# A tenth looked-up field, paired groups, and a top layer held units by samples

### Which function is being tuned?

```python
dense_out = jnp.maximum(dense_x @ w1 + b1, 0.0) @ w2 + b2            # 13 -> 8 -> 64
emb = jax.vmap(lambda t, idx: t[idx], in_axes=(0, 1), out_axes=1)(tables, sparse_x)
interaction = jnp.concatenate([emb.reshape(emb.shape[0], -1), dense_out], axis=1)
logits = jnp.maximum(interaction @ tw1 + tb1, 0.0) @ tw2 + tb2       # 1728 -> 16 -> 1
return jax.nn.sigmoid(logits)
```

### What does the change do?

- Ten fields are looked up and sixteen gathered (256 gathers, 32 chunks).
- A phase takes two whole groups: one turn of the table, one projection with 256 columns in place of two with 128, one turn back, one difference, one split. A field is six phases and a short one. The differences start from a zeroed group, so that the first group has the same form.
- The hidden layer is held units by samples: the weights are the stationary operand, the turned rows move. A chunk's two fields go to the two halves of PE's columns (`hidden_ps` partitions 0 to 63 and 64 to 127); the two sides are summed at the end.
- The picked sum of fields 0 to 8 is added before the last two phases, the last field's is added by itself; chunks not taken by then are added in `held_ps`.
- The head is ReLU on ScalarE, a product with `tw2` on TensorE, and a sigmoid, in two halves of the columns, with one store.

```diff
-    LOOKED_UP = 9
+    SIDES = 2
+    LOOKED_UP = 10
-    TURNED = 5
+    TURNED = 4
+    PAIR = 2
+    PAIRED = WHOLE // PAIR
+    FIELD_PHASES = PAIRED + 1
+    PHASES = LOOKED_UP * FIELD_PHASES
-    TURNED_TABLES = 3
+    TURNED_TABLES = 2
...
+            def turn_table(m):
...
+                    turned = tableT[:, m % TURNED_TABLES, :].rearrange("p (d k i) -> p d k i", d=DBLKS, i=SUB)
+                    rows = table[:, s % 2, first:first + PAIR * GROUP_BLOCKS, :].rearrange("p q (r d i) -> p d (q r) i", r=RUN, d=DBLKS)
                 dve.transpose(turned, rows).then_inc(tableT_ready, 1)
...
+            def take(m):
+                i = m % FIELD_PHASES
+                if i < PAIRED:
+                    dve.wait_ge(projected, m + 1)
+                    dve.transpose(own[:, 1 + PAIR * i:1 + PAIR * (i + 1), :].rearrange("p g (r h) -> p (g r) h", r=RUN),
+                                  projected_ps[m % 2][:, 0:PAIR * P].rearrange("p (r j) -> p r j", r=PAIR * RUN)).then_inc(taken_out, 1)
...
+            def project(m):
...
+                    turned = tableT[:, m % TURNED_TABLES, :].rearrange("p (d g b n) -> p d b g n", d=DBLKS, g=PAIR, b=GROUP_BLOCKS)
                     for d in range(DBLKS):
                         for b in range(GROUP_BLOCKS):
-                            last = pe.matmul(projected_ps[j % 2][b * UNITS:(b + 1) * UNITS, 0:P],
-                                             w_bd[:, (GATHERED + s) * DBLKS + d, :], turned[:, d, b, :],
+                            last = pe.matmul(projected_ps[m % 2][b * UNITS:(b + 1) * UNITS, 0:PAIR * P],
+                                             w_bd[:, (GATHERED + s) * DBLKS + d, :], turned[:, d, b, :, :],
                                              start=d == 0, stop=d == DBLKS - 1)
...
+            def add_held(n):
...
+                for k, f in enumerate(PAIRS[pair]):
+                    for d in range(DBLKS):
+                        last = pe.matmul(held_ps[0:UNITS, 0:P], w_bd[:, f * DBLKS + d, :], embT[:, n % TURNED, d, k, :],
...
             def add_chunk(n):
...
-                for e, f in enumerate(PAIRS[pair]):
-                    for d in range(DBLKS):
-                        last = pe.matmul(hidden(tg), embT[:, n % TURNED, d, e, :], w_bd[:, f * DBLKS + d, :], start=False,
-                                         stop=n == len(CHUNKS) - 1 and f == GATHERED - 1 and d == DBLKS - 1)
+                for d in range(DBLKS):
+                    for k, f in enumerate(PAIRS[pair]):
+                        last = pe.matmul(hidden(k, slice(tg * P, (tg + 1) * P)), w_bd[:, f * DBLKS + d, :],
+                                         embT[:, n % TURNED, d, k, :], start=False, stop=False)
...
+            def add_picked_sum():
...
+                for n, q in enumerate(ORDER):
+                    last = pe.matmul(hidden(n % SIDES, slice(0, BANK)), add_h[:, q, :], picked_sum[:, q * BANK:(q + 1) * BANK],
+                                     start=False, stop=n == BANKS - 1)
...
             def add_picked(n):
...
+                pe.matmul(hidden(0, slice(0, BANK)), add_h[:, q, :], picked[:, q * BANK:(q + 1) * BANK],
+                          start=False, stop=n == BANKS - 1).then_inc(picked_added, 1)
...
+            def weigh(n):
+                pe.wait_ge(active_ready, n + 1)
+                pe.wait_ge(head_weights, fill(HEAD_WEIGHTS))
+                pe.matmul(logits_ps[n][0:QS, END_COLS[n]], tw2_bd[:, :], active[:, END_COLS[n]], start=True, stop=True)                  .then_inc(logits_ready, 1)
...
+            for m in range(PHASES):
+                i = m % FIELD_PHASES
+                if 0 < m < PHASES - LEAD:
+                    project(m + LEAD)
+                for n in waiting:
+                    add_chunk(n)
+                waiting = chunks_of_phase[m]
+                if m == SIDE_CLOSED:
+                    add_picked_sum()
+                if i == PAIRED:
+                    look_up_last(m)
+                else:
+                    look_up(first_step(m))
...
+                    look_up(first_step(m) + 1)
```

More of the change, by code:

```diff
@@ L76, in embedding_mlp_kernel @@
     assert GROUP_ROWS == 1024 and BLOCK == 512 and P < REST <= H * SUB
[L77 to L94, removed]
@@ L95, in embedding_mlp_kernel @@
-    assert taken == HELD[TURNED_BEFORE]
+    assert WHOLE == PAIRED * PAIR and GATHERED % SIDES == 0 and BLOCKS == WHOLE * GROUP_BLOCKS and T4 * SUB == P and LOOKED_UP >= 3
+    DENSE_PHASE = 2
+    SIDE_CLOSED = PHASES - 2
+    FIRST_PHASE, PHASE, LAST_PHASE, ADD, ISSUED, GATHER, LANDS = 13.5, 4.9, 1.9, 0.45, 4.3, 1.272, 4.3
+    chunks_of_phase, taken, time = [], 0, FIRST_PHASE
+    for m in range(PHASES):
+        s, i = divmod(m, FIELD_PHASES)
+        here = []
+        while taken < len(CHUNKS) and DENSE_PHASE + 3 < m < SIDE_CLOSED and 0 < i < PAIRED and                 len(here) < (2 if s == LOOKED_UP - 1 else 1):
+            tg, pair = CHUNKS[taken]
+            last_gather = (tg * T4 + T4 - 1) * GATHERED + PAIRS[pair][-1] + 1
+            if time < ISSUED + GATHER * last_gather + LANDS:
+                break
+            here.append(taken)
+            taken += 1
+        chunks_of_phase.append(here)
+        time += (PHASE if i < PAIRED else LAST_PHASE) + ADD * len(here)
@@ L97, in columns, with step_of, pairs, first_step @@
+    HELD = range(taken, len(CHUNKS))
+    HELD_TURNED = [HELD[0:2], HELD[2:TURNED]]
+    def step_of(whole):
+        return whole // WHOLE * GROUPS + whole % WHOLE
+    def pairs(m):
+        return m // FIELD_PHASES * PAIRED + min(m % FIELD_PHASES + 1, PAIRED)
+    def first_step(m):
+        return m // FIELD_PHASES * GROUPS + PAIR * (m % FIELD_PHASES)
     def columns(j):
         return j // GROUPS * WHOLE + min(j % GROUPS + 1, WHOLE)
-    def differences(j):
-        return columns(j) - j // GROUPS - 1
@@ L163, in embedding_mlp_kernel @@
         picked = sb("picked", [P, B])
+        denseT = picked[:, 0:TILES * SUB]
+        bottomT = picked[0:QS * H_BOT, TILES * SUB:2 * TILES * SUB]
         def of_digits(n):
@@ L188, in embedding_mlp_kernel @@
         table_end = sb("table_end", [P, 2, GROUP_BLOCKS * D])
[L189 to L192, removed]
+        tableT = sb("tableT", [P, TURNED_TABLES, PAIR * GROUP_BLOCKS * RUN * D])
+        own = sb("own", [P, 1 + WHOLE, P])
+        spread = own[:, WHOLE - 1:1 + WHOLE, :].rearrange("p g n -> p (g n)").bitcast(f16).rearrange("p (t j) -> p t j", j=SUB)
+        diff = sb("diff", [P, 2, PAIR * P])
+        parts = sb("parts", [P, PART_SLOTS, 2, PAIR * P], f32r)
         onehot = sb("onehot", [P, SLOTS, B], f32r)
         picked_sum = sb("picked_sum", [P, B])
-        logits = sb("logits", [P, QS, TGS])
-        result = sb("result", [P, QS * TGS])
+        dense_sb = picked_sum[:, 0:TILES * SUB].rearrange("p (t k) -> p t k", k=SUB)
+        second_side, both_sides, active = (picked_sum[0:UNITS, n * BANK:(n + 1) * BANK] for n in range(3))
+        result = picked_sum[0:QS, 3 * BANK:4 * BANK]
         hidden_ps = pb("hidden_ps")
-        last_ps = pb("last_ps")
+        dense_ps = pb("dense_ps")
         looked_ps = [pb(f"looked_ps{q}") for q in range(BANKS)]
         projected_ps = [pb(f"projected_ps{k}") for k in range(2)]
+        held_ps = projected_ps[(PHASES - 2) % 2]
+        logits_ps = [dense_ps, looked_ps[0]]
+        END_COLS = [slice(0, BANK // 2), slice(BANK // 2, BANK)]
         sparse_loaded = sem("sparse_loaded")
@@ L256, in embedding_mlp_kernel @@
         bottom_ready = sem("bottom_ready")
+        add_h_zeroed = sem("add_h_zeroed")
         add_h_ready = sem("add_h_ready")
-        others_ready = sem("others_ready")
+        tw2_zeroed = sem("tw2_zeroed")
+        own_zeroed = sem("own_zeroed")
+        second_closed = sem("second_closed")
+        second_taken = sem("second_taken")
+        picked_added = sem("picked_added")
+        held_summed = sem("held_summed")
+        sides_summed = sem("sides_summed")
+        active_ready = sem("active_ready")
         logits_ready = sem("logits_ready")
@@ L265, in embedding_mlp_kernel @@
         RUN_UP = 54
[L266 to L270, removed]
+        STORE_PHASE = 1
+        ROWS_PHASE = 2
+        SUM_PHASES = (0, 1)
+        LAST_COLUMNS_PHASE = 3
+        KEY_PHASES = (4, 5)
         DENSE_WEIGHTS = 4 + 4 + 4
+        HEAD_WEIGHTS = QS + 1
         def fill(n):
@@ L337, in _ @@
                              tw1_v[:, 0:GATHERED * DBLKS, :]).then_inc(weights_gathered, DMA)
[L338 to L341, removed]
+            sp.wait_ge(tw2_zeroed, 1)
+            for q in range(QS):
+                sp.dma_start(tw2_bd[q * H_TOP:(q + 1) * H_TOP, q:q + 1], tw2).then_inc(head_weights, DMA)
+            sp.dma_start(tb2_sb[:, :], tb2.rearrange("(p o) -> p o", p=1).to_broadcast([QS, 1])).then_inc(head_weights, DMA)
             for s in range(2, LOOKED_UP):
@@ L352, in _ @@
             load_ends(LOOKED_UP - 1)
[L353 to L357, removed]
+            sp.wait_ge(result_ready, 2)
```

(241 more changed lines are left out.)

115 lines of the change are left out of this document (37 added, 78 removed).

### What did one profiled run look like?

How to read it: one execution, slowest core, us unless ns; L and a number is a source line. 1 busy time by engine, 2 the same in 40 slices (tenths; PEclk the granted TensorE clock), 3 DMA queues, 4 the chain that set the end, 5 groups by cost and what they waited for, 6 DMA issues and landing times.

```text
span 363.8 us, 6281 instructions
## 1 busy us (share of the span) xinstructions
PE 347.9 (96%) x2216; PEld 256.4 (70%) x2216; DVE 257.9 (71%) x662; ACT 245.9 (68%) x245; POOL 267.8 (74%) x286
## 2 busy tenths in 40 slices
PE   6876899999999999999999999999999999999995
PEld 5554476677777777776777777777777777777795
DVE  7893657676886688668866886688668866874651
ACT  3963957985887588758875887588759775977000
POOL 7777777777777777777777777777777777777750
PEclk9999899999999999999999999999999999999955
DMA  7998958829942992399329932992389343233330
GB/s 210 139 333 187 233 106 247 243 26 202 327 50 25 250 302 25 26 240 308 28 27 259 289 29 25 271 278 27 26 262 288 28 57 27 25 27 28 25 24 2
DMA packets 63547, 50.34 MB, mean 138 GB/s; under 512 B 20380, under 2 KB 59164, under 8 KB 63516
## 3 DMA queue, kind: packets, MB, share of 16 engines
q1 hardware_dynamic: 50618, 40.30, 38.3%
q0 software_dynamic: 8704, 8.93, 23.0%
q10 hardware_dynamic: 4194, 0.70, 1.1%
HBM read 49.76 MB, written 0.16 MB: 137 GB/s over the span
## 4 chain that ended last, share of the span: by engine, by line
POOL 70%; issue 22%; PE 4%; DVE 2%; DMA 1%; POOLq 0%; ACT 0%; ACTq 0%
POOL emb L384 70%; PE last_ps L833 3%; PE hidden_ps L867 1%; DMA emb<-in_L_rec_tables,row_index 1%; PE last_ps L867 0%; POOLq L112 0%; DVE part_f L501 0%; DVE w_bd L491 0%; DVE embT L659 0%; DVE picked_sum L649 0%; DVE picked L643 0%; ACT result L472 0%; DVE table_end L492 0%; DVE logits L743 0%; DVE wrap L741 0%
## 5 line engine op out<-in xcount | busy, mean ns | idle before, releaser
L384 POOL DMA_INDIRECT emb<-in_L_rec_tables,row_index x272 | 264.4, 972 | 83.8 <-issue 82.6
L412 ACT ACTIVATE onehot<-key,bias 128x2048 fp32r<-128x2048 int16 (+1 forms) x111 | 216.7, 1954 | 46.3 <-PE looked_ps L810 40.1
L810 PE MATMUL looked_ps<-onehot,parts 128*128 128x512 f32 x864 | 230.8, 409 | 7.1 <-DVE parts L632 6.1
L810 PEld LDWEIGHTS looked_ps<-onehot,parts 128*128 128x128 f32 x864 | 153.7, 188 | 56.1 <-issue 18.8
L606 DVE STREAM_TRANSPOSE tableT<-table 128x512 f32<-128x512 f32 x108 | 75.8, 703 | 0.3
L792 PE MATMUL projected_ps<-tableT,w_bd 128*64 128x128 f32 x864 | 70.9, 285 | 1.1 <-DVE tableT L606 1.1
L792 PEld LDWEIGHTS projected_ps<-tableT,w_bd 128*64 128x64 f32 x864 | 45.0, 136 | 34.0 <-issue 26.0
L632 DVE TENSOR_TENSOR parts<-diff,parts 128x128 fp32r<-128x128 f32 x99 | 28.4, 287 | 35.0 <-ACT parts L439 34.5
L611 DVE STREAM_TRANSPOSE own<-projected_ps 128x128 f32<-128x128 f32 x108 | 32.2, 299 | 27.3 <-PE projected_ps L792 25.9
L439 ACT ACTIVATE parts<-diff 128x128 fp32r<-128x128 f32 x99 | 29.5, 298 | 22.4 <-DVE diff L617 21.3
L617 DVE TENSOR_TENSOR diff<-own 128x128 f32<-128x128 f32 x99 | 29.2, 295 | 3.1
(11 more groups left out here) (101 smaller groups left out, 94.2 us busy)
## 6 DMA issues: line engine op xcount, KB each, us to landing
table<-in_L_rec_tables SPq DMA_DIRECT2D x8, 3072.0 KB
h_bc<-digits_dram SPq DMA_DIRECT2D x9, 512.0 KB
emb<-in_L_rec_tables,row_index POOLq DMA_INDIRECT x272, 3.6
row_bc<-digits_dram SPq DMA_DIRECT2D x7, 512.0 KB
e_bc<-digits_dram SPq DMA_DIRECT2D x18, 128.0 KB
table<-in_L_rec_tables SPq DMA_DIRECT2D x1, 1536.0 KB
table<-in_L_rec_tables SPq DMA_DIRECT2D x1, 1024.0 KB, 7.4
table<-in_L_rec_tables SPq DMA_DIRECT2D x1, 512.0 KB
```

Source lines behind the costliest of these rows:

```text
L384: pool.indirect_dma_start(out=emb[:, tg % BUFFERS, f, t4 * D:(t4 + 1) * D], out_offset=None, in_=rows_v, in_offset=bass.IndirectOffsetOnAx ...
L412: act.activation(onehot[:, j % SLOTS, cols], key[:, s % 2, cols], ACT.Sigmoid, bias=bias[:, g:g + 1], scale=-STEEP).then_inc(made, 1)
L810: last = pe.matmul(looked_ps[q][:, :], parts[:, j % SLOTS, part, :], onehot[:, j % SLOTS, q * BANK:(q + 1) * BANK], start=g == 0 and part ...
```

### How long did it take before?

| | before |
|---|---|
| time, median of 3 (lowest to highest) | 367.22 us (366.74 to 367.32) |
| profiled execution: time / span | 365.66 us / 363.8 us |
| PE (TensorE matmul) busy | 347.9 us, 96% |
| DVE (VectorE) busy | 257.9 us, 71% |
| ACT (ScalarE) busy | 245.9 us, 68% |
| POOL (GpSimd) busy | 267.8 us, 74% |
| granted TensorE clock, mean | 0.97 of full speed; 0.5 in the last two of 40 slices |
| HBM read | 49.76 MB, 137 GB/s over the span |

### What happened to the run time?

The changed kernel takes 389.01 us (median of 4 runs, 387.89 to 390.44) against 367.09 us: 1.06 times as long, 95% interval 1.0555 to 1.0645. The span goes from 363.8 to 386.0 us.

A forecast was written before the change was run, and what follows sets the result against it. The prediction took TensorE to bound the kernel: look-ups end at 340.1 - 19 + 31 - 28 + 17 + 4 = 345 us, a 15 us tail makes 360, and 3.4 above the span gives 363 us, range 355 to 371.

The forecast's parts named there:

- I allow 2 for stalls: In the sum for the end of the whole-group look-ups (345 us): 2 us allowed for all stalls.
- The rival that was named: After each field, VectorE's bursts turn tables too late for the wider projection: 1 to 1.5 us a field, 373 us; slower 0.27.
- A phase: Mid-field on TensorE: sixteen look-up products plus a 0.95 us projection, 4.9 us a phase, about 2.1 us less a field.
- The chunks: Before the tail on TensorE: two fields side by side take 0.6 us a chunk, not 1.04; 28 us become 17.
- The tail from the last group's look-up: After the whole-group look-ups: 15 us left to the end, where 23.7 us followed before.
- The gathers: On the gather queue: one every 1.28 us, 16 fewer end them 20 us earlier, before the look-ups end.
- The whole: Entire kernel: look-ups end at 345 us, span 360 us instead of 363.8, time 363 us with 3.4 us above the span.

### Why was the prediction wrong?

**The main cause.** The changed kernel is 22 us slower because TensorE stands still for 2.0 us at nine field starts, behind columns that ScalarE could have made earlier, and behind four of these waits the granted clock falls to 0.71 to 0.78 in the 6 us around and behind the wait. With only those columns moved ahead of the high part on ScalarE, the kernel took 363.3 us in place of 389.0; with only VectorE's difference moved ahead of the picks, 363.0; with the columns moved further back, 417.1. So the order of two instructions on ScalarE costs 26 us and hides a gain of about 1%.

**The step that failed: "I allow 2 for stalls".** The forecast put all waiting at 2 us, without a row behind it, and the span grew by 24.7 us through it (386.0 against 361.3 with the columns first). It took its sum from TensorE's own durations and asked of the other engines only whether they had time enough. They had: ScalarE was busy 69% and VectorE 65%. The stall came from the order. ScalarE takes its instructions in turn, and between the columns of a field's first and second group stood the making of a high part, which depends, through VectorE's difference, on the four picks, and so on the end of the field before. The Trainium skill (Trainium Architecture — The Big Picture, "Inside one NeuronCore") says that each engine has its own instruction stream and that engines meet only through semaphores; the trace agrees, with ScalarE idle for 5.80 us in front of the high part while nothing kept the columns behind it.

**What the stall cost, field by field.** Time from one field's last-group look-up to the next one's, in us, in the changed kernel and with the columns first; and the granted clock in 5.3 to 6.4 us around and behind the gap in that stretch of the changed kernel:

| up to field | 2 | 3 | 4 | 5 | 6 | 7 | 8 | 9 | 10 |
|---|---|---|---|---|---|---|---|---|---|
| changed kernel | 33.21 | 35.43 | 34.58 | 36.22 | 35.44 | 34.80 | 36.95 | 36.18 | 34.97 |
| columns first | 31.23 | 33.54 | 32.67 | 32.69 | 33.46 | 31.25 | 33.48 | 32.64 | 32.99 |
| difference | 1.98 | 1.89 | 1.91 | 3.53 | 1.98 | 3.55 | 3.47 | 3.54 | 1.98 |
| clock | 1.00 | 1.00 | 1.00 | 0.77 | 1.00 | 0.78 | 0.71 | 0.74 | 1.00 |

The differences add up to 23.8 us of the 24.7 us between the spans. Five are the wait alone, 1.95 us on average; the four in which the clock fell average 3.52, so the clock adds 1.57 us each, 6.3 in all.

**The rival that was named.** The forecast's way to slower was VectorE turning tables too late in its burst after a field. TensorE waited for tables three times only (5.3 us), all in the first field, and nearly as much (4.3 us) with the columns moved ahead. The bursts matter, but through ScalarE's order.

**What was right, or only off in size.**

- A phase: 4.90 us measured, 4.9 forecast. A field without chunks takes 31.23 us with the columns first and took 33.64 us before (54.83 to 88.47 us): 2.4 us less, forecast 2.1.
- The chunks: one adds 5.30 - 4.90 = 0.40 us to a phase in mid-field and, over a field with five of them and the columns first, (33.54 - 31.23) / 5 = 0.46 us, not 0.6. But before, one had added (36.42 - 33.64) / 4 = 0.70 us to a field, not the 1.04 between its start and the next, and three of the 27 hold one field in place of two. So they gain about 25.5 x 0.70 - 28 x 0.46 = 5 us, not 11.
- The tail from the last group's look-up: 12.4 us, forecast 15, before 23.8. The forecast read 6.2 us of chunks in the tail before; those were only the last 28 of 68 such products, which took 13.2 us in all:

```profile
L833 PE MATMUL last_ps<-w_bd,embT 128*128 128x64 f32 x68 | 13.2, 372 | 0.0
```

- The gathers: the last one is issued 9 us earlier with the columns first (342.1 us, before 351.3), not 20, but still ahead of the last group's look-up at 348.9 us. They no longer matter at the end.
- The whole: without the misplaced instruction the span is 361.3 us and the time 363.3, against a sum of 360 and 363. That match is partly luck: the look-ups end near 349 us in place of 345, mainly because the chunks gained less, the tail is 2.6 us shorter than forecast, and the time lies 2.0 us above the span in place of 3.4. And the kernel that was timed had the wait in it.

### What carries over to other kernels?

When work is grouped more coarsely, go through each engine's instructions in order at the seams (the start and end of an outer loop), and ask for each what the slowest of its inputs depends on; an instruction that waits for the end of the last round must not stand ahead of one that the next round needs first. Busy shares don't show this: an engine at 69% held up the one that sets the time. An independent order on either of two engines may cut such a chain, and moving one instruction is cheaper to try than any change of the work.

### What did the runs show of the hardware that was not expected?

A wait of 2.0 us on TensorE did not cost the same each time: behind four of nine equal gaps the granted clock fell and cost a further 1.57 us on average. Windows of the changed kernel around two such gaps (stretch, length; busy time and count; granted clock; DMA share; GB/s):

```profile
199.50:205.00 5.50, 3.61 (x18) 1.00 1.09 387
234.80:240.50 5.70, 3.70 (x13) 0.78 1.09 384
```

The engine did the same before both: 26 instructions at a clock of 1.00 in the 6.3 us up to the end of each gap. (The counts above differ because fewer products fit into a stretch at the lower clock.) With gaps of 4.4 us, when both groups' columns were moved behind the high part (417.1 us), the sixteen products took longer behind all nine gaps (5.26 to 6.74 us against 4.31 where TensorE did not wait), and the stretch from 255 to 260 us had a clock of 0.50, which is 1.2 of 2.4 GHz. The Trainium skill (TensorE: Matmul & The Clock Gate, "What's actually happening") calls the low level the default, which activity lifts; both runs agree in that the clock fell behind idle time and rose again. Why four of nine is open. In the tail of the kernel before, the clock fell to 0.5 at 345.6 us, behind short products and a wait of 0.53 us, and stayed there although TensorE was busy all the time from 346 to 359.5 us; in the tail of the changed kernel it was 1.00 until 384 us. The runs don't show why.
